# A four-layer graph network on one core: fewer tiles, the second layer's blocks closed in turns inside its loop, one one-hot made from a broadcast row

**Profile.** One profiled execution on the slowest core, in us unless ns is written; L12 is line 12 of the kernel. 1 busy time (PEld: TensorE's weight loads), 2 busy tenths in 40 slices (PEclk: granted clock), 3 DMA queues, 4 the chain that ended last, 5 costly groups with the idle time before them and its releaser, 6 DMA issues.

```text
span 5385.0 us, 80842 instructions
## 1 busy us (share of the span) xinstructions
PE 3110.1 (58%) x16434; PEld 2594.1 (48%) x16435; DVE 3255.5 (60%) x8410; ACT 1330.8 (25%) x2491; POOL 3582.7 (67%) x3706
## 2 busy tenths in 40 slices
PE   2855556555564344444442799999997444444443
PEld 1544445445554344444442477777775433443443
DVE  7537878877787444444446677777775444444443
ACT  3111112111112000000000366666664222222222
POOL 3677777777600577777775477777776577777775
PEclk9857778877867555555555899999999655555555
DMA  2356666667720222222232466766668222222225
GB/s 52 90 156 177 183 198 185 184 181 195 181 78 5 68 53 53 53 53 53 52 53 29 134 188 187 186 188 187 187 185 151 51 56 56 56 56 56 56 56 41
DMA packets 508829, 593.11 MB, mean 110 GB/s; under 512 B 95172, under 2 KB 391023, under 8 KB 508688
## 3 DMA queue, kind: packets, MB, share of 16 engines
q0 software_dynamic: 145888, 355.31, 26.6%
q1 hardware_dynamic: 362800, 236.32, 15.8%
HBM read 508.05 MB, written 83.23 MB: 110 GB/s over the span
## 4 chain that ended last, share of the span: by engine, by line
POOL 42%; issue 19%; DMA 17%; DVE 10%; PE 6%; ACT 2%; DVEq 2%; SPq 0%; POOLq 0%; ACTq 0%
POOL G L571 42%; DMA G<-tab,SRC 11%; DMA mvd<-G 4%; PE PB L424 2%; DVE ACCR L1166 2%; PE PSA L780 1%; DMA SCR<-reld 1%; DVE ACCR L1173 1%; PE PB L940 1%; PE PB L417 1%; DVEq L534 1%; DVE G L444 1%; ACT H L973 1%; DVE ACCR L1610 1%; PE PB L858 1%
## 5 line engine op out<-in xcount | busy, mean ns | idle before, releaser
L571 POOL DMA_INDIRECT G<-tab,SRC x3584 | 3453.8, 964 | 1616.1 <-issue 1051.4
L1166 DVE TENSOR_TENSOR ACCR<-ACCR,PSA 128x128 f32 (+2 forms) x3584 | 1140.2, 318 | 985.8 <-PE PSA L780 721.2
L780 PE MATMUL PSA<-G,S 128*128 128x128 f32 x3584 | 912.2, 435 | 1269.8 <-DMA G<-tab,SRC 1115.7
L780 PEld LDWEIGHTS PSA<-G,S 128*128 128x128 f32 x3584 | 784.0, 322 | 1368.2 <-DVE ACCR L1166 967.4
L1149 DVE TENSOR_TENSOR S<-PB,REL 128x512 f32<-128x512 f32 x672 | 461.3, 687 | 37.9 <-PE PSA L780 10.3
L780 PE MATMUL PSA<-FLG,S 128*128 128x256 f32 x1792 | 427.3, 382 | 2.9 <-DVE FLG L1592 2.8
L780 PEld LDWEIGHTS PSA<-FLG,S 128*128 128x128 f32 x1792 | 342.4, 191 | 147.4 <-issue 90.8
L881 PE MATMUL PB<-QTR,ST 128*128 x1792 | 352.3, 357 | 52.2 <-issue 47.1
L780 PE MATMUL PSA<-SCR,S 128*128 128x137 f32 x1792 | 332.7, 343 | 24.8 <-DVE ACCR L1166 24.7
L881 PEld LDWEIGHTS PB<-QTR,ST 128*128 128x128 f32 x1792 | 300.9, 254 | 94.4 <-issue 94.2
L780 PEld LDWEIGHTS PSA<-SCR,S 128*128 128x128 f32 x1792 | 307.1, 249 | 34.0 <-DVE SCR L1515 20.8
(11 more groups left out here) (311 smaller groups left out, 3924.5 us busy)
## 6 DMA issues: line engine op xcount, KB each, us to landing
G<-tab,SRC POOLq DMA_INDIRECT x3584, 2.5
mvd<-G SPq DMA_DIRECT2D x224, 256.0 KB
MV<-mvd SPq DMA_DIRECT2D x224, 256.0 KB
SCR<-in_ea_t SPq DMA_DIRECT2D x896, 64.0 KB
SCR<-reld SPq DMA_DIRECT2D x224, 128.0 KB
tab<-G SPq DMA_DIRECT2D x100, 128.0 KB, 1.7
tab<-H SPq DMA_DIRECT2D x58, 64.0 KB
out_x<-X SPq DMA_DIRECT2D x58, 64.0 KB
```

What stands on the lines that cost most here:

```text
L571: nc.gpsimd.indirect_dma_start(out=rows[:, slot, j, :], out_offset=None, in_=table, in_offset=bass.IndirectOffsetOnAxis(ap=SRC[:, k:k + 1] ...
L780: last = nc.tensor.matmul((PSA if banks is None else banks)[:, par, j, 0:width], S[:, slot, j, :], rhs(j), start=True, stop=True)
L1166: v_.tensor_tensor(rows, rows, banks[:, par, j, 0:width], ALU.add).then_inc(s["rows_added"], 1)
```

**Starting point.**

| | before |
|---|---|
| median of 3 runs | 5383.32 us |
| profiled execution, its own time | 5386.83 us |
| its span in the trace | 5385.0 us |
| gathers (POOL, L571) | 3584, 3453.8 us busy |
| first gather of passes 0, 2, 3, 4 | 237.59, 1779.71, 3038.39, 4221.96 us |
| last gather of pass 4 | 5340.01 us |
| granted TensorE clock, mean | 0.705 |

**Task.**

```python
def reference(x, src, dst, edge_attr, node_type, ...):
    h = relu(layernorm(x)); x = x + attention(h, ctx, ..., node_type, src, dst)      # layer 0
    h = relu(layernorm(x)); x = x + degree(h, src, dst)                              # layer 1
    h = relu(layernorm(x)); x = x + gated(h, src, dst, edge_attr, W_root, ...)       # layer 2
    h = relu(layernorm(x)); x = x + sage(h, src, dst, W_l, b_l, W_r, gamma, beta)    # layer 3

def degree(x, src, dst):           # out_deg is a histogram of src, in_deg of dst
    h = segment_sum((x * clip(in_deg, 1) ** -0.5)[src], dst)                         # loops included
    return h * (clip(out_deg, 1) ** -0.5)[:, None]

def gated(x, row, col, edge_attr, W_root, b_root, W_msg, W_src, W_dst, W_edge):
    gates = sigmoid(x[row] @ W_src + x[col] @ W_dst + edge_attr @ W_edge)
    out = segment_sum((x[row] @ W_msg) * gates, col)
    return out / maximum(segment_sum(gates, col), 1e-6) + (x @ W_root + b_root) + x
```

**Modification.**

- Edges of a block start at a multiple of 4 and no longer of 16, so that at most 879 tiles are needed; the slots stay 896, but the degree, gated and mean passes go over 220 quads (880 tiles), and the scores pass leaves the gathers of 16 slots out.
- In the scores pass VectorE's one-hot, TensorE's transposes of it and ScalarE's cast are gone. Each quad's row of destinations is loaded broadcast to 128 partitions (128 KB) and ScalarE makes the transposed one-hot with two activations.
- The degree pass runs over the tiles in the order of the blocks. Its histogram takes two quads in each of the first 110 steps; then, from step 114, every second step closes one block: residual, zeroing, norm, transpose, projection by four weights, and a store of its rows of the table. 57 turns close all blocks. The whole-array steps after the pass and its separate projection loop are gone.
- The reordering of the destination table and the clearing of the accumulators are moved on GpSimd.

```diff
-ALIGN = 16
+ALIGN = 4
+EARLY = 2
+        self.live = -(-most // QUAD)
...
+        HIST_STEPS = LIVE // 2
+        OUT_KNOWN = HIST_STEPS + BEHIND
+        FIRST = max(2 * TURNS_ALL, OUT_KNOWN + 1 + OUT_KNOWN % 2)
+        def early_turn(i, u, d, hist):
+            v = u - d - FIRST
+            if hist or v % 2:
+                return None
+            t, r = i * (UNROLL // 2) + v // 2, v // 2 % 2
+            return (t, r) if not isinstance(t, int) or 0 <= t < TURNS_ALL else None
...
         def pool_gathers(pool, n, rows, table):
-            for q in range(NQ):
+            for q in range(NQ if n == 0 else LIVE):
...
-                    k = q * QUAD + j if n in (0, 2) else in_order(q * QUAD + j)
+                    k = q * QUAD + j if n == 0 else in_order(q * QUAD + j)
+                    if n == 0 and position(k) >= LIVE * QUAD:
+                        continue
...
-            pool.wait_ge(proj[2]["inputs"], 1)
-            each(X[:, :, :], X[:, :, :], bc(ROWS[:, 0, :], node, 1), ALU.add)
-            nc.gpsimd.memset(acc2, 0.0).then_inc(acc_cleared, 1)
-            for r in range(2):
-                pool.wait_ge(proj[2]["stored"][r], 16 * NS // 2)
+            pool.wait_ge(mixed_out, 16 * TURNS_ALL)
             pool_gathers(pool, 3, G2, tab2)
...
+            def row(q, slot):                                        # SP, scores pass
+                wait(sp, scored["st_made"], q - RING + 1)
+                sp.dma_start(RELROW0[:, slot, :], relt.rearrange("(q r) e -> q (r e)", r=QUAD)[bass.ds(q, 1), :]
+                             .to_broadcast([P, QUAD * P])).then_inc(row_loaded[slot], 16)
...
-                    act_copy_onehot(act, s, q, v % 2, s["q_spread"], 0)
+                    act.wait_ge(row_loaded[slot], (turn + 1) * 16)
+                    far = RELROW0[:, slot, :]
+                    nc.scalar.activation(far, far, ACT.Square, bias=minus_p).then_inc(s["far_known"], 1)
+                    wait(act, s["q_spread"], q - 1)
+                    act.wait_ge(s["far_known"], q + 1)
+                    nc.scalar.activation(ST[:, v % 2, :, :].rearrange("p j e -> p (j e)"), far, ACT.Relu, bias=1.0, scale=-1.0
+                                         ).then_inc(s["st_made"], 1)
...
             def step(i, u, scores, messages):                        # DVE, attention loop
-                q, slot, turn, v = at(i, u, 0)
-                if scores and valid(q):
-                    onehot(0, q, v % 2)
...
+        def degree(dve, onehot, row_adder, stats, factors, out_known):   # per step: add x4, onehot,
+                if hist: low(0); high(0); low(1); high(1)                # then the parts of a turn
+                now = early_turn(i, u, 6, hist)      # X row += PSUM (root, own row, bias) -> settled
+                now = early_turn(i, u, 1, hist)      # factors of the norm
+                now = early_turn(i, u, 0, hist)      # wait rows_added, then residual, zero, stats
...
+        def pe_degree(pe):                           # turn: step 3 transpose, step 4 projection
+                    nc.tensor.matmul(PB[2 + r][:, :], HNT[:, r, :], W[:, 0:4 * D], start=True, stop=False, skip_group_check=True)
+                    nc.tensor.matmul(own, ident[:, :], HN[:, r, :], start=False, stop=False, skip_group_check=True)
+                    nc.tensor.matmul(own, ident[:, :], ROWS[:, 0, :], start=False, stop=True, skip_group_check=True
...
+            def act_degree(act):                     # turn: 0 root, 2 norm, 3 copy, 5 copy to MIXED
+                        nc.scalar.copy(MIXED[:, r, :], PB[2 + r][:, 0:2 * D]).then_inc(t_["staged"], 1)
...
+        def sp_mixed(sp):                            # SP: store the block's rows of the table
+                sp.dma_start(tab2[bass.ds(b * P, P), :], MIXED[:, r, :]).then_inc(mixed_out, 16)
...
-            c(v_.tensor_tensor(acc1, acc1, over(OUTDEG[:, :]), ALU.mult))
-            c(v_.tensor_tensor(X[:, :, :], X[:, :, :], acc1, ALU.add))
-            layer_norm(X, H)
-            dve.wait_ge(w_next, 16 * 7)
-            dve_proj(dve, 2)
```

More of the change, by code:

```diff
@@ L71, in build @@
     NQ, PARTS = sz.quads, sz.parts
+    LIVE = sz.live
     ctx = ExitStack()
@@ L172, in valid, with live, position, gathered_by @@
             return not isinstance(q, int) or 0 <= q < NQ
+        def live(q):
+            return not isinstance(q, int) or 0 <= q < LIVE
+        def position(k):
+            m, k = divmod(k, GROUP * sz.chunk)
+            g, t = divmod(k, GROUP)
+            return m * GROUP * sz.chunk + t * sz.chunk + g
+        def gathered_by(q, slot, turn):
+            if not isinstance(q, int):
+                return (turn + 1) * QUAD * 16
+            return 16 * sum(position(k) < LIVE * QUAD for n in range(slot, q + 1, RING) for k in range(n * QUAD, n * QUAD + QUAD))
         def steps(eng, fn, trailing, lead=1):
@@ L194, in layer0_steps @@
             last = sz.iters + LAG
-            at_edge = {0, sz.iters - 1, sz.iters, LAG, last - 1, last} | set(hooks)
+            at_edge = {0, sz.iters, LAG, last - 1, last} | set(hooks) | set(range(sz.iters - sz.part_iters, sz.iters))
             i = 0
@@ L242, in tiles_by, with early_steps @@
         def tiles_by(t, more):
-            return min(t * GROUP + more, T) if isinstance(t, int) else t * GROUP + more
+            return min(t * GROUP + more, LIVE * QUAD) if isinstance(t, int) else t * GROUP + more
         def after(d):
             return QUAD * (TURNS_ALL - 1) + 2 + d - NQ
+        HIST_STEPS = LIVE // 2
[7 more added lines that the diff above has]
+            return (t, r) if not isinstance(t, int) or 0 <= t < TURNS_ALL else None
+        def early_steps(eng, fn, last):
+            calm = HIST_STEPS // UNROLL
+            first = FIRST // UNROLL + 3
+            for i in range(2):
+                for u in range(UNROLL):
+                    fn(i, u, True)
+            with eng.Fori(2, calm) as i:
+                for u in range(UNROLL):
+                    fn(i, u, True)
+            for i in range(calm, first):
+                for u in range(UNROLL):
+                    fn(i, u, i * UNROLL + u < HIST_STEPS)
+            with eng.Fori(first, sz.iters - 1) as i:
+                for u in range(UNROLL):
+                    fn(i, u, False)
+            for v in range((sz.iters - 1) * UNROLL, FIRST + 2 * (TURNS_ALL - 1) + last + 1):
+                fn(v // UNROLL, v % UNROLL, False)
         def group_of(i, u, d):
@@ L489, in build @@
         ps = [edge_sems(n) for n in names]
-        scored = {k: sem(k + "_scores") for k in ("st_turned", "st_copied", "q_spread", "multiplied", "reduced", "grp_turned", "grp_copied")}
+        scored = {k: sem(k + "_scores") for k in ("far_known", "st_made", "q_spread", "multiplied", "reduced", "grp_turned", "grp_copied")}
+        row_loaded = [sem(f"row_loaded{r}_scores") for r in range(RING)]
         mv_stored = [sem(f"mv_stored{r}") for r in range(RING)]
@@ L635, in _, with store @@
             pool_gathers(pool, 4, G1, tab1)
+        def sp_mixed(sp):
+            def store(t, r):
+                sp.wait_ge(mixed["staged"], t + 1)
+                sp.sem_inc(may_go, 1)
+                wait(sp, mixed_out, t * 16)
+                sp.sem_inc(may_go, 1)
+                b = turn_block(sp, t)
+                sp.dma_start(tab2[bass.ds(b * P, P), :], MIXED[:, r, :]).then_inc(mixed_out, 16)
+            for r in range(2):
+                store(r, r)
+            with sp.Fori(1, TURNS_ALL // 2) as k:
+                for r in range(2):
+                    store(k * 2 + r, r)
+            if TURNS_ALL % 2:
+                store(TURNS_ALL - 1, 0)
         def sp_edge_rows(sp):
@@ L674, in sp_layer0 @@
             s = ps[0]
+            def row(q, slot):
+                wait(sp, scored["st_made"], q - RING + 1)
+                sp.sem_inc(may_go, 1)
+                sp.dma_start(RELROW0[:, slot, :], relt.rearrange("(q r) e -> q (r e)", r=QUAD)[bass.ds(q, 1), :]
+                             .to_broadcast([P, QUAD * P])).then_inc(row_loaded[slot], 16)
             def step(i, u, scores, messages):
+                q, slot, _, _ = at(i, u, EARLY)
+                if scores and valid(q):
+                    row(q, slot)
                 q, slot, turn, _ = at(i - LAG, u, 0)
@@ L690, in step @@
                                  G2[:, slot, :, D:2 * D]).then_inc(mv_stored[slot], 16)
+            for q in range(EARLY):
+                row(q, q)
             layer0_steps(sp, step)
@@ L728, in _ @@
             sp.dma_start(WA, a["wa"].rearrange("t i o -> i t o")).then_inc(w_next, 16)
-            sp.dma_start(SRCPM, a["src_pm"]).then_inc(hist_in, 16)
+            flat = a["src_pm"].rearrange("p t -> (p t)")
+            sp.dma_start(SRCPM, flat[0:P * HC].rearrange("(p t) -> p t", p=P)).then_inc(hist_in, 16)
+            sp.wait_ge(ps[1]["rows_added"], T)
+            with nc.allow_non_contiguous_dma(reason="single words"):
+                for m in range(PARTS):
```

(143 more changed lines are left out.)

148 lines of the change are left out of this document (74 added, 74 removed).

**Predicted.** The prediction took every pass to be bound by GpSimd's gathers. Its terms, 120 (degree pass's end) + 28 (gated) + 26 (mean) + 30 (attention) = 204 us saved, gave 5180 us, range 5135 to 5228 us.

**Outcome.** Faster: a run takes 3.5% less time than it did.

The changed kernel takes 5192.12 us, median of 8 runs (5188.4 to 5197.14), against 5382.07 us for the kernel before on the same chip (5379.05 to 5385.32): a ratio of 0.9647, 95% interval 0.9636 to 0.9657, 190 us less. Its profiled execution spans 5194.9 us, so the two traces stand 190.1 us apart.

The account below looks back on a forecast made before the run.

Parts of the forecast that it names:

- The end of the degree pass: Between degree and gated pass: residual, norm, projection and table stores hidden under the gathers, gated gathers starting earlier, 120 us saved.
- The last landing: End of the degree pass: with 16 fewer gathers the last one was expected to land in 14 us, at 2892.
- the 25 us that the last turns take at the mean pass's end: Behind the degree pass's last landing: last turns take as long as at the mean pass's end, 25 us.
- VectorE's doubled histogram: Degree pass: about 4 us of VectorE work in a 5 us step, so it stays under the gathers.
- The mean pass: Mean pass: 16 gathers fewer of the slow kind, 1.65 us each, 26 us saved.
- The gated pass: Gated pass: 16 slow gathers fewer, rows twice as long, about 28 us saved.
- the wait of 37 us behind the gated pass: End of the gated pass: the 37 us before the next table is ready were to stay.
- The price of an empty slot: Ends of gated and mean pass: each gather of the slow kind costs 1.25 + 0.40 = 1.65 us.
- The attention pass: Attention loop: 20 us from 16 gathers fewer and some 10 us from one one-hot less on VectorE, 30 us in the sum.
- VectorE's relief: Attention loop: one one-hot less on VectorE, busy 80% of the stretch, should return some 10 us, no more.
- the pauses for the maxima: Attention loop: these pauses were to stay, limiting the return from one one-hot less to some 10 us.
- the way to a slower kernel: Broadcast row's 128 KB per quad stretching each of 224 quads by 1 us: about 5400 us; chance of slower 0.03.

**Why the prediction was right.**

The forecast was 5180 us and 204 us of gain; measured were 5192.12 us and 190 us. The main cause is that the norm, the projection and the table's stores of the degree pass's blocks were moved under its gathers, one block at a time, in steps called turns. With that alone undone the kernel took 5298.24 us beside 5391.23 us for the kernel before, which is 98 us more than the changed kernel when both are taken as ratios, and the pause without gathers between the degree and the gated pass was 148.2 us and not 50.3 us. The second cause is that each of four passes makes 16 gathers fewer, for tile slots that hold no edge (empty slots, which all gathered the table's row 0): with all 896 slots put back alone the kernel took 5285.18 us, 85 us more by ratio. The two add up to 183 of the 190 us. The new way to make the scores pass's one-hot adds nothing that can be seen: with the old way put back alone the kernel took 5195.63 us, a ratio of 0.965 against 0.9647.

The mechanism was right, and the four terms came to 110, 34, 26 and 20 us where 120, 28, 26 and 30 us were forecast. That their sum is off by no more than 14 us is in part luck: two terms were 10 us too high each, and one was 6 us too low for a reason that the forecast did not give.

- **The end of the degree pass, forecast 120 us.** It gave 110.3 us: 19.0 us in the gathers and 91.3 us in the pause. The last landing was put at 14 us and took 15.02 us. The term that was mis-sized is what follows it. The forecast took the 25 us that the last turns take at the mean pass's end; 50.3 us less 15.0 us leaves 35.3 us. The timeline of ScalarE in the changed kernel shows why. These are the norms behind the degree pass's last landing at 2872.64 us:

```profile
2874.55 0.49 ACT L1114 ACTIVATE SCR<-X,MASK 128x128 f32 x1 [0.30 <-issue]
2881.55 0.49 ACT L1114 ACTIVATE SCR<-X,MASK 128x128 f32 x1 [1.94 <-PE PB L914]
2886.72 0.49 ACT L1114 ACTIVATE SCR<-X,MASK 128x128 f32 x1
2891.90 0.49 ACT L1114 ACTIVATE SCR<-X,MASK 128x128 f32 x1
2897.08 0.49 ACT L1114 ACTIVATE SCR<-X,MASK 128x128 f32 x1
```

  And these are the ones behind the mean pass's last landing at 5170.16 us:

```profile
5176.66 0.49 ACT L1243 ACTIVATE SCR<-SCR,MASK 128x128 f32<-128x128 f32 x1 [2.21 <-DVE MASK L1416]
5182.43 0.49 ACT L1243 ACTIVATE SCR<-SCR,MASK 128x128 f32<-128x128 f32 x1 [0.55 <-DVE MASK L1416]
5188.20 0.49 ACT L1243 ACTIVATE SCR<-SCR,MASK 128x128 f32<-128x128 f32 x1 [0.55 <-DVE MASK L1416]
```

  The degree pass has five norms left and the mean pass three, 5.2 to 7 us apart. The schedule in the code has it so: in the degree pass, where a step handles four tiles of 128 edges (a quad), a turn starts every second step from step 114 on, so the last of 57 starts at step 226, and four start behind the last quad's step, 219; in the mean pass they start every fourth step from the pass's beginning on, and two start behind step 219. When no gather holds the steps apart, a turn still takes its 5 us; two turns more are the 10 us that were missed, though the turns of the two passes do different work and no run varied their number. With empty slots that landed in 2.5 us the same wait was 36.8 us, so 34 us are the turns themselves.

- **VectorE's doubled histogram stays under the gathers.** Right: the degree pass's 880 gathers take 1098.1 us, 1.25 us each, with the histogram and the turns in the loop, and 1097.3 us with the turns taken out. In the part with the histogram VectorE was busy 348.83 of 550 us, some 3.2 us in a step of 5 us, where about 4 us had been assumed.

- **The mean pass, forecast 26 us.** Measured 25.5 us: 19.9 us in the gathers and 5.6 us behind them.

- **The gated pass, forecast 28 us.** Measured 34.1 us: 45.4 us less in the gathers, 11.3 us more in the wait behind them. The forecast took slower landings of longer rows. In the traces 20 of the 45.4 us are the 16 gathers, and the rest is that POOL waited 26.6 us for gathered rows to be used near the pass's end before, and does not wait there now. The forecast that the wait of 37 us behind the gated pass would stay was wrong by 11.3 us: POOL issues its last gather earlier than the late landings let the pass end. The chain of waits of the changed kernel has the edge features landing late there:

```profile
4003.62 22.62 DMA SCR<-in_ea_t
4026.28 2.08 PE PB L1038 x8
```

  With the empty slots' indices spread over different rows this long landing is gone from the chain, and the wait is 25.6 us. So it too goes back to the gathers of one row, though how they hold up the edge features' transfers was not tested.

- **The price of an empty slot, 1.65 us.** It was read from a growing landing time, 1.25 us of issue and 0.40 us more, and does not hold for any number of slots: with 16 more in every pass the cost was 85 us for 64 slots, 1.33 us each on average, since turns are done while the empty slots land.

- **The attention pass, forecast 30 us: 20 us for 16 gathers, 10 us for VectorE's relief, as the pauses for the maxima stay.** Measured 20.2 us, from the span's start to the degree pass's first gather (1779.7 us against 1759.5 us). The gathers gave theirs. The 10 us are the term that failed, and not because relief is worth nothing: the pauses did not stay. POOL's waits of over 0.5 us grew from 50.0 to 63.8 us, and yet the time from first to last gather fell by 23.2 us; the 16 gathers are 20 us of that, so the issuing of the others got some 17 us shorter. As far as it was tested, it is the loads of the broadcast rows that lengthen the waits: with the old one-hots and the new transfers together the kernel took 5218.31 us, 23 us more than with the old one-hots alone, and the waits were 66.6 us against 53.7 us. The forecast used those transfers only as the way to a slower kernel, at 1 us per quad; they cost 20.4 / 224 = 0.09 us per quad, and should have stood in the sum.

**What to carry to other kernels.**

Where passes wait for a table that the pass before writes, look first at the stretch in which the bounding engine issues nothing, and move that work under the pass itself, block by block; what stays behind the last piece is the length of one turn times the turns still open, so count in the schedule how many start behind the last piece. Work that is shifted from a busy engine to a transfer has to be priced on both sides, even when the DMA engines look a third idle. Padding is work too: count what each padded tile costs in issue, and don't let all of it read one address.

**What the runs showed of the hardware that was not expected.**

**Gathers of one row land late.** A gather whose 128 indices all name one row is issued in 1.25 us like any other, but a series of them lands later and later: 14.6 to 15.0 us behind its issue at the end of a pass of 880 slots, 20.2 to 23.5 us at the end of 896. With the same number of gathers over 128 different rows the last one landed in 2.4 to 2.5 us. This alone was worth 54 us in the changed kernel and 65 us in the kernel before.

**Gathers take longer to issue when they begin beside a VectorE instruction that reads two operands from SBUF.** In the attention pass of the kernel before, 160 of 896 gathers took over 1.05 us; in its degree, gated and mean passes 0, 2 and 2 of 896. The longest lie beside VectorE's scans with two or more SBUF operands, as in this timeline of the kernel before:

```profile
617.00 2.35 DVE L1446 TENSOR_TENSOR_SCAN ACCR<-FLG,small,ACCR 128x1024 f32<-128x1024 bf16 x1
617.64 2.46 POOL L571 DMA_INDIRECT G<-tab,SRC  x1 [0.30 <-issue]
619.38 2.29 DVE L1449 TENSOR_TENSOR_SCAN ACCR<-FLG,ACCR 128x1024 f32<-128x1024 bf16 x1
620.41 2.02 POOL L571 DMA_INDIRECT G<-tab,SRC  x1 [0.30 <-issue]
622.74 0.95 POOL L571 DMA_INDIRECT G<-tab,SRC  x1 [0.30 <-issue]
```

The two gathers that begin during a scan take 2.46 and 2.02 us, and each ends 0.75 us after its scan; so do all 19 long gathers beside scans in this pass, by 0.75 or 0.76 us. The next one, begun after the scan, takes 0.95 us. The one-hots tell the same. The attention pass of the kernel before reads their numbers from SBUF: of 194 gathers that began while such a one-hot ran, 103 took over 1.05 us. The changed kernel's attention pass has one one-hot left, of the same size, with its numbers in PSUM: of 130 gathers that began beside it, none did. Of its 106 gathers that began beside the product of two SBUF operands (`SCR<-MV,SCR`), 79 did. In all, 98 of its 880 gathers are over 1.05 us, 67 and 75 in two other traces of the same loop; with both one-hots back as they were it is 153 of 880. No run changed the operands' place and nothing else. The Trainium skill, GPSIMD Engine Reference, section Specifications, says that GpSimd's SBUF interfaces are shared with VectorE and that instructions of VectorE with two SBUF inputs contend for them. The trace agrees, with the numbers above.
